# Order of evictions, sign conversions, finishing and loads at the seam between layer 0 and layer 1

### What does this kernel compute?

```python
x = x + _L0_cond_ref(x, itok_B_0_7, L0_cond_W, L0_cond_Wr, L0_cond_A, L0_cond_B)   # x W^T + gated low-rank experts
x = x + _L1_cond_ref(x, L1_cond_W, L1_cond_b, condB_coeff, mask_Bx4096x4096_ik1)
x = x + _L2_cond_ref(x, L2_cond_weight, itok_B_3_7)                                # one weight of 8 for each batch
x = x + _L3_cond_ref(x, L3_cond_A, L3_cond_B, itok_B_3_7)                          # rank-16 product
# layer 1:
output = jnp.einsum('bsi,oi->bso', hidden_states, W) + b
sign = (2 * mask - 1).astype(hidden_states.dtype)
diff = jnp.einsum('bsi,bio->bso', hidden_states, sign)
return output + diff * coeff[:, None, None]
```

### What does the change do?

The SyncE queue issues the first two mask tiles ahead of the store of result 4 of pair 2, mixes the W1 loads with the mask loads, loads mask tiles 8 to 10 ahead of the stores of pair 3 and tile 11 after the first of them, and loads the input of batch 1 after four of its stores; tiles 12 and 13 stand between the last stores. On ScalarE and VectorE the signs and the finishing stand between a result's addition and its split. Results 6 and 7 of pair 3 stay in PSUM until after the first and second eviction of layer 1.

```diff
--- before.py
+++ after.py
@@ -406,27 +406,39 @@
             load_in1(0)
             sp.wait_ge(product_done, 4 * HALF)
             load_w_sum(3, near, near)
-            store_x1(QUAD, HALF)
             load_tile(0, None)
             load_tile(1, None)
+            store_x1(QUAD, HALF)
             store_x1(QUAD, HALF + 1)
-            load_tile(2, None)
-            load_tile(3, None)
+            load_w1(0)
+            load_w1(1)
             store_x1(QUAD, HALF + 2)
-            for i in range(HALF):
-                load_w1(i)
+            for q in (2, 3):
+                load_tile(q, None)
+                load_w1(q)
             store_x1(QUAD, HALF + 3)
-            for i in range(HALF, OT):
-                load_w1(i)
+            for q in range(HALF, RAW_RING):
+                load_w1(q)
             for q in range(HALF, RAW_RING):
                 load_tile(q, None)
-            for i in range(OT):
+            sp.wait_ge(ids_landed, 16)
+            expert = id_of(0)
+
+            for q in range(RAW_RING, RAW_RING + 3):
+                load_tile(q, expert)
+            store_x1(QUAD + 1, 0)
+            load_tile(RAW_RING + 3, expert)
+            for i in range(1, HALF):
                 store_x1(QUAD + 1, i)
             load_in1(1)
-
-            sp.wait_ge(ids_landed, 16)
-            expert = id_of(0)
-            for q in range(RAW_RING, len(TILES)):
+            store_x1(QUAD + 1, HALF)
+            store_x1(QUAD + 1, HALF + 1)
+            load_tile(RAW_RING + 4, expert)
+            store_x1(QUAD + 1, HALF + 2)
+            load_tile(RAW_RING + 5, expert)
+            store_x1(QUAD + 1, HALF + 3)
+
+            for q in range(RAW_RING + 6, len(TILES)):
                 layer, t, i = TILES[q]
                 if layer == 2 and i == 0 and t > 0:
                     expert = id_of(t)
@@ -888,23 +900,30 @@
             gap_exp(QUAD + 1)
             split_x_sum(FOURTH)
             split_x_sum(FIRST)
-            for j in range(HALF):
-                evacuate_sum(QUAD, HALF + j)
-                if j > 0:
-                    sign(j - 1)
+            evacuate_sum(QUAD, HALF)
+            sign(0)
+            evacuate_sum(QUAD, HALF + 1)
+            sign(1)
+            evacuate_sum(QUAD, HALF + 2)
+            evacuate_sum(QUAD, HALF + 3)
             split_gated(QUAD + 1)
+            sign(2)
+            split_tile(0)
+            split_tile(1)
             sign(3)
-            for q in range(RING):
-                split_tile(q)
+            split_tile(2)
+            split_tile(3)
             for j in range(HALF):
                 evacuate_sum(QUAD + 1, j)
                 sign(RING + j)
-            for j in range(HALF):
+            for j in range(2):
                 evacuate_sum(QUAD + 1, HALF + j)
 
             for q in range(RING, len(TILES)):
                 after_tile(q - RING)
                 split_tile(q)
+                if q < RING + 2:
+                    evacuate_sum(QUAD + 1, HALF + 2 + q - RING)
                 if q - RING in AFTER_L2:
                     split_rank(AFTER_L2[q - RING])
             for q in range(len(TILES) - RING, len(TILES)):
@@ -1208,27 +1227,37 @@
             for j in range(HALF):
                 add_sum(QUAD, HALF + j, part[0], bank[j])
                 split_sum(QUAD, HALF + j)
+
+            add_part(5 * HALF, part[1], part[1], 0)
+            finish(0)
             split_gated(QUAD + 1)
-
-            finish(0)
-            for j in range(HALF):
+            for j in range(1, HALF):
                 add_part(5 * HALF + j, part[1], part[1], j)
-                if j + 1 < RING:
-                    finish(j + 1)
-                split_tile(j)
-            for j in range(HALF):
-                add_sum(QUAD + 1, j, part[0], bank[j])
-                split_sum(QUAD + 1, j)
-                finish(RING + j)
-            for j in (0, 2):
-                for s in range(2):
-                    add_sum(QUAD + 1, HALF + j + s, part[1], bank[last_bank(j + s)])
-                for s in range(2):
-                    split_sum(QUAD + 1, HALF + j + s)
+                finish(j)
+                split_tile(j - 1)
+
+            def add_last(i):
+                if i < HALF:
+                    add_sum(QUAD + 1, i, part[0], bank[i])
+                else:
+                    add_sum(QUAD + 1, i, part[1], bank[last_bank(i - HALF)])
+
+            add_last(0)
+            split_tile(3)
+            split_sum(QUAD + 1, 0)
+            for i in range(1, HALF + 1):
+                add_last(i)
+                finish(RING + i - 1)
+                split_sum(QUAD + 1, i)
+            add_last(HALF + 1)
+            split_sum(QUAD + 1, HALF + 1)
 
             for q in range(RING, len(TILES)):
                 after_tile(q - RING)
                 split_tile(q)
+                if q < RING + 2:
+                    add_last(HALF + 2 + q - RING)
+                    split_sum(QUAD + 1, HALF + 2 + q - RING)
                 if q - RING in AFTER_L2:
                     split_rank(AFTER_L2[q - RING])
             for q in range(len(TILES) - RING, len(TILES)):
```

### What did one profiled run look like?

How to read it: one execution, slowest core, us unless ns; L and a number is a source line. 1 busy time by engine, 2 the same in 40 slices (tenths; PEclk the granted TensorE clock), 3 DMA queues, 4 the chain that set the end, 5 groups by cost and what they waited for, 6 DMA issues and landing times.

```text
span 633.2 us, 10069 instructions
## 1 busy us (share of the span) xinstructions
PE 614.0 (97%) x3864; PEld 555.3 (88%) x3864; DVE 459.6 (73%) x672; ACT 346.8 (55%) x442; POOL 19.0 (3%) x31
## 2 busy tenths in 40 slices
PE   8999999999999985899999999999999999999996
PEld 6988888888888874799999999999999999999996
DVE  4764455567743866799879979979979979979752
ACT  5442142242314243776687677776766766866551
POOL 2200001000000400000000000000000000000000
PEclk9999999999999997999999999999999999999999
DMA  8828397697759947996876786776786777576311
GB/s 341 319 73 284 119 338 270 226 379 273 238 184 327 408 143 275 372 333 213 308 229 220 294 241 204 301 248 205 298 242 221 296 232 218 182 226 203 129 67 66
DMA packets 59984, 154.31 MB, mean 244 GB/s; under 512 B 6178, under 2 KB 23586, under 8 KB 58914
## 3 DMA queue, kind: packets, MB, share of 16 engines
q1 hardware_dynamic: 55618, 145.82, 66.7%
q10 hardware_dynamic: 4320, 7.87, 3.3%
HBM read 120.11 MB, written 33.55 MB: 243 GB/s over the span
## 4 chain that ended last, share of the span: by engine, by line
PE 87%; DMA 4%; DVE 4%; ACT 2%; issue 2%; SPq 1%; POOL 0%; ACTq 0%; DVEq 0%
PE sums L470 86%; DMA w_raw<-in_w 1%; DVE lo_ring L1080 1%; DMA raw<-in_mask 1%; ACT raw L777 1%; DMA x<-x_stage 1%; DMA w_full<-in_w 1%; DVE raw L1068 1%; DVE x_sum L1052 1%; ACT x_stage L767 1%; DVE part L1045 0%; SPq L262 0%; PE sums L559 0%; DVE x_stage L1057 0%; POOL w_raw L455 0%
## 5 line engine op out<-in xcount | busy, mean ns | idle before, releaser
L470 PE MATMUL sums<-in,hi_ring 128*128 128x256 f32 (+1 forms) x1536 | 263.6, 321 | 8.7 <-DVE in L1096 8.6
L470 PEld LDWEIGHTS sums<-in,hi_ring 128*128 128x128 f32 x1536 | 220.6, 192 | 26.4 <-DVE in L1096 9.2
L1080 DVE TENSOR_TENSOR lo_ring<-raw,hi_ring 128x1024 fp32r<-128x1024 f32 x128 | 156.9, 1226 | 12.6 <-ACT hi_ring L789 12.1
L789 ACT ACTIVATE hi_ring<-raw 128x1024 fp32r<-128x1024 f32 x128 | 134.7, 1053 | 26.7 <-DVE raw L1068 18.4
L470 PE MATMUL sums<-in,lo_ring 128*128 128x256 f32 x1024 | 143.3, 283 | 0.0
L470 PEld LDWEIGHTS sums<-in,lo_ring 128*128 128x128 f32 x1024 | 136.1, 191 | 5.1
L470 PE MATMUL sums<-in,w_hi 128*128 128x512 f32 x480 | 126.7, 396 | 1.1 <-ACT w_hi L712 0.5
L470 PEld LDWEIGHTS sums<-in,w_hi 128*128 128x128 f32 x480 | 87.8, 188 | 19.1 <-DVE in L926 1.1
L1068 DVE TENSOR_TENSOR raw<-raw,w_full 128x1024 f32<-128x1024 f32 x64 | 78.1, 1220 | 27.2 <-ACT raw L777 24.2
L777 ACT ACTIVATE raw<-raw,coeff_pair 128x1024 f32<-128x1024 int32 x64 | 78.9, 1233 | 13.2 <-DMA raw<-in_mask 10.3
L470 PE MATMUL sums<-in,w_lo 128*128 128x512 f32 x240 | 66.8, 395 | 0.0
(11 more groups left out here) (98 smaller groups left out, 383.4 us busy)
## 6 DMA issues: line engine op xcount, KB each, us to landing
raw<-in_mask SPq DMA_DIRECT2D x64, 512.0 KB, 4.4
raw<-in_w SPq DMA_DIRECT2D x64, 512.0 KB, 3.9
x<-x_stage SPq DMA_DIRECT2D x64, 256.0 KB, 3.4
in<-x SPq DMA_DIRECT2D x8, 2048.0 KB, 8.4
raw_x<-in_x SPq DMA_DIRECT2D x16, 512.0 KB, 8.1
out<-stage ACTq DMA_DIRECT2D x30, 256.0 KB, 4.2
w_raw<-in_w SPq DMA_DIRECT2D x8, 512.0 KB, 11.9
sum_raw<-in_w SPq DMA_DIRECT2D x8, 512.0 KB, 4.9
```

What stands on the lines that cost most here:

```text
L470: mm = pe.matmul(o, w, v, start=first and n == 0, stop=last and n == len(parts) - 1, skip_group_check=True)
L789: act.activation(hi_ring[:, q % RING, :, :], raw(q % RAW_RING), ACT.Copy).then_inc(hi_ready, 1)
L1080: dve.tensor_tensor(lo_ring[:, q % RING, :, :].rearrange(flat), raw(q % RAW_RING).rearrange(flat), hi_ring[:, q % RING, :, :].bitcast(F32) ...
```

### How fast was the old version?

| what | value |
|---|---|
| median of 3 runs | 635.21 us (635.11 to 636.41) |
| the profiled execution, its own time | 634.95 us |
| its span | 633.2 us |
| TensorE matmul busy | 614.0 us, 97% |
| VectorE busy | 459.6 us, 73% |
| ScalarE busy | 346.8 us, 55% |
| mean of the moved data | 244 GB/s |

### What was expected?

The prediction took TensorE to set the end: 2.2 + 1.9 + 8.35 us of waits and slow clock won, less 5 us for a late store, gives 7.5 us; likeliest 627.5 us, between 623 and 632.

### Faster or slower?

Change in run time: -0.43%.

The changed kernel takes 632.73 us (median of 7 runs, 631.97 to 633.45) against 635.21 us for the kernel before beside it. The ratio is 0.9957, 95% interval 0.9945 to 0.9970: faster by 2.5 us, a third of the 7.7 us forecast and outside the range of 623 to 632 us. The profiled execution's span is 630.2 us, against 633.2 us before.

What follows compares the result with a forecast made beforehand.

Steps and rivals of the forecast that it cites:

- What the seam gains or loses: TensorE's passage from layer 0 into layer 1: after it, from 266.26 us, TensorE runs 359.51 us without a wait.
- The first wait: TensorE's 2.22 us wait for the third last-quad sum; about 2.2 us gone as signs and finishing overlap the eviction chain.
- The third wait: TensorE's 1.90 us wait for a mask load issued after the last store, landing 8.26 us later; loading ahead wins 1.9 us.
- One store was to be late by some 5 us: In pair 3, a store queued behind mask tiles and the 2 MB input takes some 5 us off the gain.
- The slow clock after the second wait: After TensorE's 6.68 us wait for the first layer-1 eviction, a group takes 3.78 instead of 2.11 us: 1.67 us to win.
- The forecast's way to a slower kernel: Three later pairs of sums each wait 8.26 instead of 2.86 us for stores: 16.2 us new waits, about 638.9 us; chance 0.07.

### Why was the prediction wrong: two stores late one after the other, and the clock with them?

The main cause: the change took most of the engines' work out of TensorE's way, but it also put 512 KB tiles and a 2 MB input ahead of the stores of layer 0's last results. Those results share two stage buffers, so each waits for a landing. In the kernel before, these stores landed 2.5 to 3.5 us after their issue; now two of them landed after 8.62 and 8.78 us, one behind the tiles and one behind the input. ScalarE waited 16.3 us in all for landings, and of a possible 12.5 us only 2.5 were won (635.21 to 632.73 us). With the input alone moved behind the stores the kernel took 628.5 us (ratio 0.9912 [0.9879, 0.9945]); with two more stage buffers besides, it took 623.98 us (0.9824 [0.9801, 0.9846]), all of the sums still in the same order on each engine.

Point by point:

- What the seam gains or loses was to reach the end almost one for one. Right. The ninth layer-1 tile starts 2.76 us earlier and the kernel is 2.48 us faster. It held within about a microsecond in other runs: with the input last the tile starts at 256.83 us and the time is 628.5 us, with the new order of ScalarE and VectorE alone 266.75 and 638.45, with two more stage buffers 252.09 and 623.98 (before, 263.19 and 635.21). It held less well where TensorE was still slow after that tile: with tiles and input both behind the stores the tile started 3.04 us earlier than before and the span was only 0.6 us shorter, as the next three groups took 3.78, 1.91 and 2.42 us.
- The first wait, 2.2 us for the third sum, was to go. It went: TensorE runs through from layer 0's last product into the first three layer-1 tiles. The reason given, signs and finishing beside the chain of sums, was only part of it: with the engines' new order and the loads in their old places 1.27 us of this wait stayed.
- The third wait, 1.9 us for the late mask tile, was to go. Right, there is no wait after the sixth tile. The early mask loads do carry weight: with the engines' new order but the loads in their old places, that wait grew to 9.55 us and the kernel was slower than before, 638.45 us.
- One store was to be late by some 5 us, so that TensorE waits about 1 us at its fourth layer-1 tile and about 4 us at its fifth. This step failed. The mechanism was right, stage buffers tied to landings behind loads, and its size was not. Four stores were late: those of results 0 and 1 behind the mask tiles, landing after 8.42 and 8.62 us, and those of results 4 and 5 behind the input, after 8.78 and 7.01 us; nothing waited for that of result 5. Result 2 waited 6.71 us for the landing of result 0 and result 6 waited 5.71 us for that of result 4. Result 5 waited 2.63 us for result 3, whose store took 3.47 us but had been put off by the first pair. TensorE waited 4.15, 2.16 and 0.91 us, 7.22 us for the 5 us forecast. The forecast had read from the full transfer engines that stores queue, but charged the delay once and gave the first pair about 1 us. It let the early tiles fill a stretch of half-idle transfer engines, 220 to 240 us, while they were issued at 214 to 218 us and the engines were full up to 226 us. With the early tiles and the input both behind the stores there was no wait at the fourth tile, and 0.80 and 0.92 us at the two after it.
- The slow clock after the second wait, 1.67 us, was counted as won in full, with "a little more where the clock stays high", although 5 us of waits were to stay. This failed too, and went the other way. After the 4.15 us of wait the granted clock of TensorE was 0.50 from 240 to 244 us, the 1.2 GHz level, and two groups took 2.47 us more than at 2.4 GHz. The Trainium skill, page "TensorE: Matmul & The Clock Gate", Part 1, says that the throttled state is the default and that activity releases it; these rows agree, with 0.50 after the wait and 1.00 again from 248 us on.
- So what was to stay of waits and slow clock came to 7.22 + 2.47 = 9.69 us where the forecast had 5, and the gain to 12.47 - 9.69 = 2.78 us instead of 7.5 (12.47 us is what stood to be won: 2.22 + 6.68 + 1.90 us of waits and 1.67 us of slow clock).
- The forecast's way to a slower kernel was that each of three later pairs of results waits 8.26 us for its stores. In part this happened: the stores of two pairs, results 0 and 1 and results 4 and 5, landed 7.0 to 8.8 us after their issue, and the change still came out faster.

Neither half of the change is faster by itself. The queue's new order with the engines' old one took 639.75 us (1.0070 [1.0053, 1.0087]), the engines' new order with the old queue 638.45 us (1.0056 [1.0035, 1.0076]); both together took 632.73 us. The engines' order makes the mask tiles urgent and, in the old queue, also later: the ninth was issued at 248.44 instead of 247.19 us, behind the stores of results 6 and 7. The early tiles and the input make the stores late. Moving tiles and input both behind the stores did not settle it either: 633.64 us (0.9980 [0.9959, 1.0001], which does not tell it from the kernel before), with 3.87 us of wait for the mask tile and 2.62 us for the input. What the W1 and mask loads mixed in another order add by themselves was not tried apart from the rest.

### What carries over to other kernels?

A load moved ahead of a store is paid by whoever waits for the store's landing. Before moving it, count the megabytes that will stand ahead of every store of a ring, divide by the rate of the full queue, and follow each late landing through the ring to the engine that sets the end, not only the first or the worst one. If the ring has two buffers, two more at the one congested stretch, in memory that is already dead, can be worth as much as the best order of the queue: here 4.5 us by the medians (628.50 to 623.98), against 4.2 us for moving the input behind the stores.

### What did the runs show of the hardware?

- In the changed kernel, with the queue full, the transfers moved 410 to 414 GB/s for 21 us on end. A 256 KB store landed in 2.5 us at the least and, behind loads, in up to 9.06 us. The three early mask tiles account for about 4 us of it: the store of result 0 landed 8.48 us after its issue with them ahead (four stage buffers) and 4.43 us with them behind (tiles and input last). Their 1.57 MB take 3.8 us at 410 GB/s, an estimate from that rate. The Trainium skill, page "DMA: Bandwidth & Descriptors", section "Two DMAs through the same engine are not ordered", says that within one queue of one engine the descriptors start in order; the landings agree with that: in the changed kernel the third early tile landed at 227.68 us, and the store issued after it, result 0's, at 228.25 and 229.95 us.
- The clock fell after a short wait too. With the engines' new order alone, a wait of 1.90 us at 236.4 to 238.3 us, 9 us after another of 1.27 us, was followed by a group of 3.11 us instead of 2.0 and a granted clock of 0.68:

```profile
236.00:240.00 4.00, 2.10 (x10) 1.58 (x9) 3.23 (x5) 1.94 (x3) 0.00 (x0) 0.89 0.74 248
240.00:244.00 4.00, 4.00 (x18) 3.49 (x17) 3.25 (x6) 1.94 (x3) 0.00 (x0) 0.68 0.40 134
```

In the changed kernel a wait of 2.16 us was followed by a group at full speed, 2.11 us. Why these two differ was not tested.
